# Cross attention with the keys on the partitions, and with maxima from a pass of their own

**Profiler page.** The page is one execution under the profiler, slowest core; times in us unless marked ns, Lnnn a source line. Parts: engine busy times, 40 slices in busy tenths (PEclk is TensorE's granted clock), DMA queues, the critical chain, the costliest instruction groups (busy, mean ns, idle before and its releaser), DMA issues. The chain is left out here.

```text
span 2274.4 us, 36329 instructions
## 1 busy us (share of the span) xinstructions
PE 2178.4 (96%) x12710; PEld 1887.7 (83%) x12710; DVE 1169.2 (51%) x2420; ACT 1050.1 (46%) x2243; POOL 315.9 (14%) x379
## 2 busy tenths in 40 slices
PE   7999999999999997999999999999999999998889
PEld 5888888888888786999989899898998999876567
DVE  4211111111112376777767677676676777645654
ACT  4111111111111354766767667666676766732643
POOL 0000000000000012031040401304022040000100
PEclk9999999999999998999999999999999999999799
DMA  6222222222221674002020020201102000384232
GB/s 223 84 65 74 67 71 83 65 74 75 64 74 47 201 273 178 20 10 98 20 90 20 16 94 20 95 16 67 47 15 99 11 15 11 116 306 162 77 68 93
DMA packets 138119, 187.66 MB, mean 83 GB/s; under 512 B 23616, under 2 KB 103744, under 8 KB 135904
## 3 DMA queue, kind: packets, MB, share of 16 engines
q1 hardware_dynamic: 137952, 185.54, 24.5%
HBM read 132.04 MB, written 53.48 MB: 82 GB/s over the span
## 5 line engine op out<-in xcount | busy, mean ns | idle before, releaser
L1110 DVE TENSOR_TENSOR probsT_part<-psum,probsT_part 128x512 fp32r<-128x512 f32 x544 | 375.9, 691 | 308.4 <-ACT probsT_part L1038 307.5
L964 PE MATMUL psum<-probsT_part,values_part 128*128 128x256 f32 x3264 | 498.8, 289 | 9.3 <-DVE probsT_part L1110 9.3
L964 PEld LDWEIGHTS psum<-probsT_part,values_part 128*128 128x128 f32 x3264 | 450.8, 190 | 51.1 <-DVE probsT_part L1110 15.1
L939 PE MATMUL psum<-keysT_part,queries 128*128 128x512 f32 (+1 forms) x1728 | 484.9, 406 | 4.0 <-PEq L270 4.0
L1038 ACT ACTIVATE probsT_part<-psum 128x512 fp32r<-128x512 f32 x544 | 324.4, 597 | 333.8 <-PE psum L951 333.8
L1030 ACT ACTIVATE scores<-scores,minus_max 128x512 f32<-128x512 f32 (+1 forms) x576 | 398.6, 693 | 0.0
L387 PE MATMUL psum<-wk_part,key_rowsT_part 128*128 128x512 f32 x1632 | 379.7, 392 | 13.0 <-DVE wk_part L597 10.2
L387 PE MATMUL psum<-wv_part,key_rowsT_part 128*128 128x512 f32 x1632 | 376.8, 389 | 2.0 <-DVE wv_part L597 2.0
L387 PEld LDWEIGHTS psum<-wk_part,key_rowsT_part 128*128 128x128 f32 x1632 | 308.4, 189 | 78.2 <-issue 12.7
L1097 DVE TENSOR_SCALAR_CACHE_REDUCE scores<-psum 128x512 f32<-128x512 f32 (+1 forms) x576 | 364.5, 653 | 5.8 <-PE psum L939 5.8
L387 PEld LDWEIGHTS psum<-wv_part,key_rowsT_part 128*128 128x128 f32 x1632 | 305.8, 188 | 67.5 <-DVE wv_part L597 4.1
(11 more groups left out here) (161 smaller groups left out, 1626.0 us busy)
## 6 DMA issues: line engine op xcount, KB each, us to landing
k_scratch<-k_out SPq DMA_DIRECT2D x34, 512.0 KB, 2.9
v_scratch<-v_out SPq DMA_DIRECT2D x34, 512.0 KB, 3.2
k_raw<-k_scratch SPq DMA_DIRECT2D x8, 2176.0 KB, 8.5
v_raw<-v_scratch SPq DMA_DIRECT2D x8, 2176.0 KB, 14.0
key_rows<-in_ctxT SPq DMA_DIRECT2D x32, 512.0 KB, 4.1
wo_raw<-in_Wo SPq DMA_DIRECT2D x16, 1024.0 KB, 6.5
w_raw<-in_Wq SPq DMA_DIRECT2D x20, 512.0 KB, 5.6
q_scratch<-q_part SPq DMA_DIRECT2D x16, 512.0 KB, 3.4
```

What stands on the lines that cost most here:

```text
L939: mm = eng.matmul(ps[:, S_BANK + n % 3, 0:width], queries[:, m, s, (n % 2) * P:(n % 2 + 1) * P], keysT[k][:, at:at + width], start=(i == 0 ...
L964: mm = eng.matmul(ps[:, O_BANK + m % 2, 0:ROWS], values[s][:, 2 * p + k, :], probsT[v][:, (m + p) % 2, k, :], start=(p == 0 and k == 0 and ...
L1110: eng.tensor_tensor(probsT[1][:, (m + p) % 2, :, :], ps[:, T_BANK + (m + p) % 2, :].rearrange("p (k r) -> p k r", r=ROWS), probsT[0][:, (m ...
```

**Old kernel.**

| | before |
|---|---|
| median of 3 runs | 2276.2 us (2275.47 to 2277.35) |
| profiled execution, its span | 2276.18 us, 2274.4 us |
| TensorE busy | 2178.4 us, 96% |
| VectorE, ScalarE, GpSimd busy | 51%, 46%, 14% |
| TensorE busy from 853 to 1953 us (cross attention) | 1061.52 of 1100 us |
| granted TensorE clock there | 0.98 |
| moved by DMA | 187.66 MB |

**Reference program.**

```python
q = (latents @ Wq).reshape(bsz, q_len, HEADS, HEAD_DIM).transpose(0, 2, 1, 3)
k = (kv @ Wk).reshape(bsz, kv_len, KV_HEADS, HEAD_DIM).transpose(0, 2, 1, 3)
v = (kv @ Wv).reshape(bsz, kv_len, KV_HEADS, HEAD_DIM).transpose(0, 2, 1, 3)
q = rms_norm(q, q_norm_w)
k = rms_norm(k, k_norm_w)
...
scores = jnp.einsum('bhgqd,bhkd->bhgqk', qg, k) * scale
probs = jax.nn.softmax(scores.astype(jnp.float32), axis=-1).astype(q.dtype)
out = jnp.einsum('bhgqk,bhkd->bhgqd', probs, v)
```

**Patch.** Cross attention now goes by units of two heads, that is 512 query columns. The scores have the keys on the partitions, so the probabilities need no turning, and a step takes two key tiles of 128 by 512 (six score products and six value products). The maxima of the next unit come from one pass of high parts with the queries on the partitions (34 chunks), reduced by VectorE straight from the accumulators. Their negatives are put on a diagonal, spread over the partitions by a product, and added to each score tile by a product of 32 rows. ScalarE takes the exponential in place in the accumulators, copies it out for the sums and makes the high part; VectorE makes the low part; GpSimd adds the copies up, and TensorE sums them over the partitions. Keys are turned and split in `project_inputs`, as are the values, and both are stored and loaded as two parts. The loops of the attention are unrolled.

```diff
...
+                product(V_BANK, par, wv_piece, HID_TILES if first else None).then_inc(s_v, 1)
+                if first:
+                    eng.wait_ge(s_const, 16)
+                wait(eng, s_krow, t + 1)
+                wait(eng, s_klo, t)
+                for h in range(KV_HEADS):
+                    mm = eng.transpose(ps[:, T_BANK + h // 4, (h % 4) * P:(h % 4 + 1) * P],
+                                       k_out[:, par, h * DIM:(h + 1) * DIM], core.ident[:, :])
+                mm.then_inc(s_kt, 1)
...
+            def high_keys(i, par):
+                wait(eng, s_kt, 2 * i + par + 1)
+                wait(eng, s_kst[par], 32 * i)
+                eng.activation(kT_out(0, par).rearrange("p (b n) -> p b n", n=BANK), ps[:, T_BANK:T_BANK + 2, :],
+                               ACT.Copy).then_inc(s_khi, 1)
...
+            def low_keys(i, par):
+                wait(eng, s_khi, 2 * i + par + 1)
+                eng.tensor_tensor(kT_out(1, par).rearrange("p (b n) -> p b n", n=BANK), ps[:, T_BANK:T_BANK + 2, :],
+                                  kT_out(0, par).bitcast(F32).rearrange("p (b n) -> p b n", n=BANK),
+                                  ALU.subtract).then_inc(s_klo, 1)
...
+def pair_parts(n):
+    first = 2 * n % 5
+    if first < 4:
+        return [(slice(first, first + 2), slice(0, 2))]
+    return [(slice(4, 5), slice(0, 1)), (slice(0, 1), slice(1, 2))]
...
+SUM_AT, SPREAD_AT, SHIFT_AT = (2, 2), (4, 2), (STEPS - 1, 0)
+MAX_PLACES = ([(s, place) for s in range(STEPS - 1) for place in range(3 if s in (6, 8, 10) else 2)])[:MAX_SLOTS]
...
+    def take_output(self, eng, u):
+        eng.wait_ge(self.s_pv, STEPS * (u + 1))
+        eng.tensor_copy(self.o_raw[:, :], self.ps[:, self.O_BANK, :]).then_inc(self.s_oc, 1)
...
+            for u in range(1, UNITS):
+                j = u // 2
+                eng.wait_ge(s_s, STEPS * u)
+                if u + 2 < UNITS:
+                    shared.load_queries(eng, q_scratch, u + 2)
+                if u % 2 == 0:
+                    shared.load_keys_lo(eng, k_scratch, j, 1)
+                    if j + 1 < KV_HEADS:
+                        shared.load_keys_hi(eng, k_scratch, j + 1)
+                    eng.wait_ge(s_pv, STEPS * u)
+                    load_values(j, 1)
...
+                for s in range(1, STEPS):
+                    n = STEPS * u + s
+                    if u < LAST:
+                        eng.wait_ge(s_copy, n + 1)
+                    else:
+                        eng.wait_ge(s_lcopy, s + 1)
+                    wait(eng, s_add, adds(u, s) - 1)
+                    eng.tensor_tensor(sums[:, u % 2, :, :], sums[:, u % 2, :, :], copies[:, adds(u, s) % 2, :, :],
+                                      ALU.add).then_inc(s_add, 1)
...
+            def maxima(u, k, bank):
+                for c, chunk, at in max_columns(k):
+                    width = at.stop - at.start
+                    mm = eng.matmul(ps[:, bank, at], queries[:, u % 3, 0, c * P:(c + 1) * P],
+                                    keysT_hi[u // 2 % 2][:, chunk * BANK:chunk * BANK + width], start=True, stop=True)
+                return mm
+            def spread_shift(u, bank):
+                eng.wait_ge(s_spike, u + 1)
+                return eng.matmul(ps[:, bank, :], ones_r[:, :], spike[:, :, :].rearrange("p c n -> p (c n)"),
+                                  start=True, stop=True)
...
+            def beside(u, s, place):
+                if (u, s, place) not in SLOTS:
+                    return
+                number, kind, k = SLOTS[(u, s, place)]
+                bank = AUX + number % 2
+                wait(eng, s_used, number - 1)
+                if kind == "max":
+                    if k == 0:
+                        wait_unit(u + 1)
+                    mm = maxima(u + 1, k, bank)
...
+            def scores(u, s, t):
+                n = STEPS * u + s
+                bank = (2 * n + t) % 5
+                if n == 0:
+                    eng.wait_ge(s_fmax, MAX_SLOTS)
+                wait(eng, s_lo, n - 2 + t)
...
+                at = slice((2 * s + t) * P, (2 * s + t + 1) * P)
+                for i, (k, q) in enumerate(PASSES):
+                    eng.matmul(ps[:, bank, :], (keysT_hi[u // 2 % 2], keysT_lo)[k][:, at], queries[:, u % 3, q, :],
+                               start=(i == 0), stop=False)
+            def subtract_max(u, s):
+                n = STEPS * u + s
...
+                for t in range(2):
+                    at = slice(32 * t, 32 * (t + 1))
+                    mm = eng.matmul(ps[:, (2 * n + t) % 5, :], ones_r[at, :], shift[at, u % 2, :], start=False, stop=True)
+                mm.then_inc(s_s, 1)
+            def weigh_values(n, t):
+                u, s = n // STEPS, n % STEPS
+                if t == 0:
+                    eng.wait_ge(s_lo, n + 1)
+                    if s == 0:
+                        wait(eng, outputs.s_oc, u)
...
+                for i, (v, p) in enumerate(PASSES):
+                    mm = eng.matmul(ps[:, O_BANK, :], values[:, v, 2 * s + t, :], probs[p][:, n % 3, t, :],
+                                    start=(s == 0 and t == 0 and i == 0), stop=(s == STEPS - 1 and t == 1 and i == 2))
+                if t == 1:
+                    mm.then_inc(s_pv, 1)
...
+            for k in range(MAX_SLOTS):
+                wait(eng, s_fmax, k - 4)
+                maxima(0, k, k % 5).then_inc(s_first, 1)
+            spread_shift(0, AUX + 1).then_inc(s_first, 1)
+            for u in range(UNITS):
+                for s in range(STEPS):
+                    n = STEPS * u + s
+                    scores(u, s, 0)
+                    beside(u, s, 0)
+                    scores(u, s, 1)
+                    subtract_max(u, s)
+                    beside(u, s, 1)
+                    if n >= 2:
+                        weigh_values(n - 2, 0)
+                    beside(u, s, 2)
+                    if n >= 2:
+                        weigh_values(n - 2, 1)
...
+            def exponential(n):
+                eng.wait_ge(s_s, n + 1)
+                for banks, tiles in pair_parts(n):
+                    ins = eng.activation(ps[:, banks, :], ps[:, banks, :], ACT.Exp)
+                ins.then_inc(s_exp, 1)
+            def copy(u, s):
+                n = STEPS * u + s
+                eng.wait_ge(s_exp, n + 1)
+                if s == 0:
+                    wait(eng, outputs.s_tot, u - 1)
+                    target = sums[:, u % 2, :, :]
+                else:
+                    wait(eng, s_add, adds(u, s) - 2)
+                    target = copies[:, adds(u, s) % 2, :, :]
+                for banks, tiles in pair_parts(n):
+                    ins = eng.activation(target[:, tiles, :], ps[:, banks, :], ACT.Copy)
+                ins.then_inc(s_copy, 1)
+            def high_probs(n):
+                eng.wait_ge(s_exp, n + 1)
+                wait(eng, s_pv, n - 2)
+                for banks, tiles in pair_parts(n):
+                    ins = eng.activation(probs[0][:, n % 3, tiles, :], ps[:, banks, :], ACT.Copy)
+                ins.then_inc(s_hi, 1)
...
+            def chunk_maximum(u, k, bank):
+                columns = max_columns(k)
+                c, chunk = columns[0][0:2]
+                count = len(columns)
+                return eng.tensor_reduce(peaks[:, u % 2, c:c + count, chunk],
+                                         ps[:, bank, :].rearrange("p (c n) -> p c n", c=count), AX.X, ALU.max)
+            def spike_of(u):
+                shape = [P, TILES, P]
+                eng.tensor_reduce(minus_max[:, u % 2, :], peaks[:, u % 2, :, :], AX.X, ALU.max,
                                   negate=True).then_inc(s_max, 1)
+                eng.wait_ge(s_max, u + 1)
+                eng.scalar_tensor_tensor(out=spike[:, :, :], in0=core.ident[:, :].unsqueeze(1).broadcast_to(shape),
+                                         scalar=1.0 / 32, in1=over_last(minus_max[:, u % 2, :], shape),
+                                         op0=ALU.mult, op1=ALU.mult).then_inc(s_spike, 1)
...
+            def low_probs(n):
+                eng.wait_ge(s_hi, n + 1)
+                for banks, tiles in pair_parts(n):
+                    ins = eng.tensor_tensor(probs[1][:, n % 3, tiles, :], ps[:, banks, :],
+                                            probs[0][:, n % 3, tiles, :].bitcast(F32), ALU.subtract)
+                ins.then_inc(s_lo, 1)
...
+            for k in range(MAX_SLOTS):
+                eng.wait_ge(s_first, k + 1)
+                chunk_maximum(0, k, k % 5).then_inc(s_fmax, 1)
...
+                    use(u, s, 0)
+                    if n > 0:
+                        low_probs(n - 1)
+                    use(u, s, 1)
+                    use(u, s, 2)
+                    if u > 0 and s == 1:
+                        outputs.take_output(eng, u - 1)
+                    if u < LAST and s == STEPS - 2:
+                        eng.wait_ge(s_used, SLOTS[(u, *MAX_PLACES[-1])][0] + 1)
```

(228 more changed lines are left out.)

624 lines of the change are left out of this document (205 added, 419 removed).

**Predicted.** TensorE was taken to bound the attention: about 120 us won over 16 units, less 31 us for keys' turns, 8 us for first maxima and 20 us for stalls, about -61 us, giving 2215 us, range 2185 to 2260.

**Outcome.**

| | before | after |
|---|---|---|
| median | 2275.84 us (2272.75 to 2277.35, 4 runs) | 2324.14 us (2320.23 to 2324.59, 4 runs) |
| after over before | | 1.02, 95% interval 1.0184 to 1.0217 |
| span of the profiled execution | 2274.4 us | 2322.1 us |
| from the start to the attention's first product | 876.2 us | 910.3 us |
| from there to its last value product | 1114.5 us | 1111.1 us |

The change made the kernel 2% slower. By stages of the profiled spans it is 34.1 us more in front of the attention, 3.4 us less in it, 17.0 us more behind it, together 47.7 us.

What follows compares the result with a forecast made beforehand.

Steps and rivals of the forecast that it cites:

- a pair of subtractions costs between one and two slots, 4 to 8 us a unit: Cross attention on TensorE: 32-row products overlap in the array, so a unit's 34 subtractions cost 4 to 8 us.
- The other TensorE terms of a unit: Attention, two heads: about 69 us before; after, 53.8 us of 512-wide products, 61.5 us with subtractions, sums and shift.
- the 1.2 us a unit set aside for stalls: Attention units: the shift waiting for the last maximum, and small stalls at unit ends, cost 20 us in all.
- The turned keys: Projection ahead of the attention: the keys' 272 turns move there and cost 31 us back.
- the first unit's maxima: Attention start: 34 maxima with nothing beside them go at VectorE's 0.69 us, 24 us against 16 before: 8 us.
- The way in which it was to end slower: Attention steps: the exponential, copy, high part, low part chain paces at 3.95 us, 95 us more; slower had chance 0.10.
- the warning's 2310 us: Whole kernel: forecast time of about 2310 us if that chain paces the 272 attention steps at 3.95 us.

**Why the prediction was wrong.**

The forecast was 2215 us, 61 us faster; the kernel took 2324.14 us against 2275.84 us, 2% slower.

The main cause of the slowdown is the way in which the maxima are subtracted: two products of 32 rows in every step, between products of 128 rows. The pair costs TensorE 0.63 us, which is 2.8 ordinary slots (a slot is the 0.227 us from one 128-row product of 512 columns to the next). With the same subtraction over all 128 rows, and nothing else changed but the scale of the diagonal, the kernel took 2270.38 us, 54 us less and 0.3% faster than the kernel before; with the subtraction left out it took 2155.73 us. So the pair costs 168 us in all, and its 32-row form alone turns a small gain into the loss.

**The step that failed: "a pair of subtractions costs between one and two slots, 4 to 8 us a unit".** It measured 10.6 us a unit of two heads (units of 66.8 us with the pair, 56.2 us without). The forecast read the price from four 32-row products of the self attention that overlap, 0.114 us busy for one; they have 256 columns, half of what one of the pair has. The overlap is real here too: with both subtractions on the same 32 rows the kernel took 2381.97 us, 58 us more. But that row shows products inside a run of 32-row products, not the way into such a run and out of it. The trace before had the way in: the first run of 32-row products there starts 0.54 us after the first of two 128-row products, where two slots are 0.45 us.

```profile
2117.81 0.61 PE L1473 MATMUL psum<-a_w_part,a_xnT_part 128*128 128x512 f32 x2
2118.35 0.50 PE L1497 MATMUL psum<-a_kT,a_qT 32*128 32x128 f32 x8
```

In the trace after, the pair begins 0.31 us after the product before it, the next product comes 0.43 us after the pair, and the one behind it 0.34 us later, where 0.23 us is usual; the weights for the pair and for the product behind it are loaded only when these start, not one product ahead. The Trainium skill, in "TensorEngine Tiling (Array Packing)", section "Tiling Modes", states that a change of the tiling mode drains the engine. The trace agrees in effect: by our estimate one slot of the 0.63 us is the streaming of the overlapped pair (the second product added 0.22 us a step once it could not overlap), and some 0.40 us are the way in and out; no run here separates a drain from the late weight loads.

**The other TensorE terms of a unit.** 238 ordinary products at 0.226 us, 53.8 us, was right (the cadence after is 0.227 us). Two heads before were put at 69 us; the products that spread the sums stand 68.6 us apart for two heads. The pairs, the sums and the shift together were put at 61.5 - 53.8 = 7.7 us a unit and took 66.8 - 54.0 = 12.8 us: 10.6 us for the pairs, 1.8 us for the two steps with the sums and their spreading (4.72 us each instead of 3.83), 0.4 us for the rest. So the 1.2 us a unit set aside for stalls did not show. All told a unit was forecast at 62.7 us and took 66.8, so 15 units give 62 of the 109 us that lie between forecast and measurement.

**The turned keys, and the first unit's maxima.** The keys' turns moved into the projection were put at 31 us, and the stages ahead of the attention took 34.1 us more. The maxima of the first unit, with nothing beside them, were put at 8 us more than the first scores before; from the attention's first product to the first subtraction it took 26.0 us, where before it took 16.5 us to the first turn, 9.5 us more. Both sums came out close; neither was tested by a run of its own.

**Two things that the sum did not hold.** Behind the last value product the kernel took 17.0 us longer. TensorE waits 12.3 us there for the low parts of the output weights, against 2.9 us before, and two weight pairs are now split within the attention where four were before. But 6.6 of the 12.3 us end another chain: the store of the last unit's output waited 10.1 us for GpSimd, and the load of the next weights, whose buffer was free by 2029.7 us, stood behind it in the queue. No run tests this, and the rest of the 17 us was not traced to one cause.

```profile
2044.17 0.34 SPq L858 DMA_DIRECT2D o_scratch<-o_part  x1
2044.56 0.43 SPq L188 DMA_DIRECT2D wo_raw<-in_Wo  x1
...
2050.61 2.00 ACT L198 ACTIVATE wo_part<-wo_raw 128x1024 fp32r<-128x1024 f32 x2 [14.85 <-DMA wo_raw<-in_Wo]
...
2052.98 9.34 PE L182 MATMUL psum<-wo_part,oT_parts 128*128 128x512 f32 x31 [6.57 <-DVE wo_part L202]
```

And the last unit is slow: TensorE stood still for 7.5 us in its ninth step until the first attention outputs for the projection were loaded. With those two loads issued a unit earlier the kernel took 2314.52 us, 9.6 us less. The 62 us of the units, these 17.0 and 9.6 us, and the 3.1 us and 1.5 us by which the turned keys and the first maxima were short make some 93 of the 109 us; the rest stays open.

**The way in which it was to end slower** was the chain of exponential, copy, high part and low part, at 3.95 us a step. The mean step came out at just that, 3.97 us from the first subtraction to the last (271 steps between 936.3 and 2012.9 us), but not by the chain: ScalarE waited 296.7 us for TensorE's subtractions, and without these the same chain ran units at 56.2 us. That the warning's 2310 us lies near the measured 2324 us is luck.

**What to carry to other kernels.**

A product of a few rows between products of 128 rows is not cheap because the array could hold several: read its price from the starts of the products before and behind it, not from its own busy time. A trace that holds one such run, as the one before did, is enough for a first look. A small overlapped run must save more than its way in and out costs, here about 0.40 us; two products of 512 columns did not, and padding them to 128 rows was the better form. And when loads for the next stage go through one queue, put those whose data are long ready ahead of the stores that wait for the current work.

**What the runs showed of the hardware that was not expected.**

- Two 512-column products on different rows of 32 start together and cost 0.63 us between products of 128 rows; on the same rows 0.22 us a step more (units of 70.5 us against 66.8, 17 steps); over 128 rows, one after the other, 0.45 us.
- After the stop of 7.5 us in the last unit the granted clock of TensorE was 0.50, the lower of its two levels (1.2 GHz), for the next 6 us, and products came at 0.43 us instead of 0.227. Stretches after, TensorE alone (length, busy, granted clock, DMA share, GB/s):

```profile
1971.99:1979.40 7.41, 0.00 (x0) 0.73 0.62 184
1979.40:1985.50 6.10, 6.02 (x14) 0.50 0.50 206
1986.00:2012.00 26.00, 26.00 (x111) 1.00 0.12 41
```
